# Attention on 128 chosen rows, in four slabs of four heads, with unread matrix products on TensorE in three waits

## Chip, core and metric

One core of one Trainium2 chip runs the whole program in one launch. The metric is the time on the device in microseconds, given as the median of several executions. "Before" was run three times.

## What is computed

Four sublayers in a row, each `x = x + layernorm(f(layernorm(x)))`, on x of 2 x 2048 tokens with 128 features, float32: a state-space mixer, a mixture of 12 experts, a linear recurrence, and the one that this change is about. That last sublayer scores every token, takes the 64 best tokens of each of the two sequences, runs attention and a gated feed-forward on these 128 rows alone, and writes them back; the other tokens go through unchanged ahead of the layer norm. Cut to what matters:

```python
_, idx = jax.lax.top_k(x @ w_router, CAP)              # CAP 64
x_sel = jnp.take_along_axis(x, idx[:, :, None], axis=1)
qkv = (rmsnorm(x_sel, g1) @ W_qkv.T).reshape(Bq, CAP, 3, H, HD)   # H 16, HD 8
att = softmax(where(mask, -inf, einsum('bqhd,bkhd->bhqk', q, k) / sqrt(HD)))
o = jnp.einsum('bhqk,bkhd->bqhd', att, v)
x_attn = o @ W_out.T
h2 = rmsnorm(x_sel + x_attn, g2)
out = x.at[..., idx].set(x_sel + x_attn + (silu(h2 @ W1.T) * (h2 @ W2.T)) @ W3.T)
```

## The kernel before

The program is written out engine by engine, each engine with its own list of instructions and waits on semaphores. There is no scheduler: what stands in an engine's list runs in that order. The first three sublayers work on 32 tiles of 128 tokens. At the end of the third, VectorE picks the 64 best tokens of each sequence, a chain of small DMAs on SyncE's queue and GpSimd's (lines 532 to 537 and 662) turns them into row numbers, and GpSimd's indirect DMA of line 665 gathers the 128 rows into XS. All other rows of the output have been computed by then, and their stores are under way.

From there on the block on the chosen rows runs, once, with one tile of 128 rows (64 of each sequence; a mask `amask` keeps the sequences and the later tokens apart). Its order is set by four counters: `s_vd` (steps of VectorE), `s_pd` (products of TensorE), `s_ad` (steps of ScalarE), and `s_dve`, on which VectorE's `settle()` waits for its own earlier results. The steps, with their lines:

- VectorE waits for the gather, `row_norm` and `rms` give the normalised rows HN (1349 to 1351). Each has a square root on ScalarE in the middle (1397).
- TensorE transposes HN (1934), ScalarE copies the result as hT (1668). TensorE makes q, k and v from it, in this order (1936 to 1938), into three PSUM tiles, and ScalarE copies all three (1670, 1672, 1674).
- All 16 heads of 8 features are done at once: VectorE multiplies kT, repeated 16 times, by a head mask into kM of 128x2048 (1354). TensorE multiplies it by qT in four products of 512 columns (1942), which gives the scores of four heads each.
- VectorE adds the mask to each of the four (1358), then takes the maximum of all 16 heads in one instruction of 2048 columns (1363) and subtracts it in one (1365). ScalarE takes the exponential of all in one (1676). VectorE sums it up (1367).
- TensorE transposes the 16 matrices (1947), four to a PSUM tile; ScalarE evicts each tile (1679); TensorE multiplies each head's matrix by its part of v (1951). VectorE scales by the reciprocal sums into O (1372).
- O is transposed (1955), copied (1681) and projected (1957); the sum XA with the normalised rows (1376), `rms` again, transposed (1959), copied (1684), the two feed-forward products (1963, 1965), silu on ScalarE (1687), the product (1381), the third projection (1969), the sum (1383), `row_norm` (1385), the last sum (1386), and GpSimd scatters the 128 rows into the output (668).

The order on TensorE between k and the exponential, word for word:

```python
pe.wait_ge(s_vd, 2)
pe.wait_ge(s_ad, 4)
for i in range(4):
    pe.matmul(PB[i][:, :], qT[:, :], kM[:, i * 512:(i + 1) * 512], start=True, stop=True).then_inc(s_pd, 1)
pe.wait_ge(s_ad, 5)
```

Of the kernel before, what the change touches and what calls it, by code (L numbers as in the profile page):

```python
# [16 lines left out]
ALU = mybir.AluOpType  # L17
# [3 lines left out]
P = 128  # L21
# [51 lines left out]
def build(nc, u, mixer_w, later_w, wup, wdown, bias_up, bias_down, out):  # L73
    with ExitStack() as ctx:
# [176 lines left out]
        kT = tail(P)  # L251
# [155 lines left out]
        tw3 = tw[:, :].rearrange("p (t k) -> p t k", k=TOPK)  # L407

# [134 lines left out]
        def _(pool):  # L543
# [122 lines left out]
            pool.wait_ge(s_vd, 9)  # L666
# [5 lines left out]
        def _(v):  # L672
# [666 lines left out]
            def rms(dst, src):  # L1339
# [12 lines left out]
            v.wait_ge(s_ad, 3)  # L1352
            kM3 = kM.rearrange("p (h k) -> p h k", h=AH)
            vstep(v.tensor_tensor(kM3, kT[:, :].unsqueeze(1).broadcast_to([P, AH, P]),
                                  hmask[:, :].unsqueeze(2).broadcast_to([P, AH, P]), ALU.mult))
            for i in range(4):
                v.wait_ge(s_pd, 4 + i + 1)
                step(v.tensor_tensor(SM[:, i * 512:(i + 1) * 512].rearrange("p (h k) -> p h k", h=4),
                                     PB[i][:, :].rearrange("p (h k) -> p h k", h=4),
                                     amask[:, :].unsqueeze(1).broadcast_to([P, 4, P]), ALU.add))  # L1360
            settle()
            SM3 = SM.rearrange("p (h k) -> p h k", h=AH)
            step(v.tensor_reduce(mx[:, :], SM3, AX.X, ALU.max))
            settle()
            vstep(v.tensor_tensor(SM3, SM3, mx[:, :].unsqueeze(2).broadcast_to([P, AH, P]), ALU.subtract))
            v.wait_ge(s_ad, 5)
            step(v.tensor_reduce(sm[:, :], SM3, AX.X, ALU.add))
# [11 lines left out]
            for i in range(3):  # L1379
                v.wait_ge(s_ad, 12 + i)  # L1380
                vstep(v.tensor_tensor(gg[i][0:FC[i], :], u1[i][0:FC[i], :], PB[4][0:FC[i], i * P:(i + 1) * P], ALU.mult))
# [5 lines left out]
            assert vd[0] == 9, vd  # L1387
# [3 lines left out]
        def _(act):  # L1391
# [277 lines left out]
            act.wait_ge(s_pd, 2)  # L1669
            act.copy(qT[:, :], PB[1][:, 0:P]).then_inc(s_ad, 1)  # L1670
            act.wait_ge(s_pd, 3)
            act.copy(kT[:, :], PB[2][:, 0:P]).then_inc(s_ad, 1)
            act.wait_ge(s_pd, 4)
            act.copy(vv[:, :], PB[3][:, 0:P]).then_inc(s_ad, 1)
            act.wait_ge(s_vd, 3)
            act.activation(SM, SM, ACT.Exp, scale=float(HD) ** -0.5).then_inc(s_ad, 1)
            for i in range(4):
                act.wait_ge(s_pd, 8 + i + 1)
                act.copy(PT[:, i * 512:(i + 1) * 512], PB[i][:, :]).then_inc(s_ad, 1)
            act.wait_ge(s_pd, 14)  # L1680
# [11 lines left out]
        def _(pe):  # L1692
# [239 lines left out]

            pe.wait_ge(s_vd, 1)
            pe.transpose(PB[0][:, 0:P], HN[:, :], ident[:, :]).then_inc(s_pd, 1)
            pe.wait_ge(s_ad, 1)
            pe.matmul(PB[1][:, 0:P], wl("wqkv", 0, D), hT[:, :], start=True, stop=True).then_inc(s_pd, 1)
            pe.matmul(PB[2][:, 0:P], wl("wqkv", D, 2 * D), hT[:, :], start=True, stop=True).then_inc(s_pd, 1)
            pe.matmul(PB[3][:, 0:P], hT[:, :], wl("wqkv", 2 * D, 3 * D), start=True, stop=True).then_inc(s_pd, 1)
            pe.wait_ge(s_vd, 2)
            pe.wait_ge(s_ad, 4)  # L1940
            for i in range(4):
                pe.matmul(PB[i][:, :], qT[:, :], kM[:, i * 512:(i + 1) * 512], start=True, stop=True).then_inc(s_pd, 1)
            pe.wait_ge(s_ad, 5)
            for i in range(4):
# [4 lines left out]
            for h in range(AH):  # L1949
                pe.wait_ge(s_ad, 6 + h // 4)  # L1950
                m = pe.matmul(PB[4][:, h * HD:(h + 1) * HD], PT[:, h * P:(h + 1) * P], vv[:, h * HD:(h + 1) * HD],
                              start=True, stop=True)
# [78 lines left out]
```

## Time and profile before

| | us |
|---|---|
| median of 3 runs (lowest, highest) | 803.7 (800.75, 810.54) |
| the profiled execution | 803.79 |
| its span on the core | 802.1 |
| TensorE, VectorE, ScalarE, GpSimd busy in it | 483.5, 477.8, 371.1, 254.1 |
| mean granted TensorE clock | 0.782 of full speed |

The profile is of one execution. A timeline gives each instruction's start and length and, in brackets, how long its engine had been idle and what ended that; PE is the matrix product on TensorE, PEld its weight load, DVE VectorE, ACT ScalarE, POOL GpSimd. [...]

### The profile page before, as it was taken

The numbers are of one execution on the slowest core, as the hardware profiler recorded it, in microseconds if no ns is written. First come the engines' busy times: TensorE is split into PE (matmuls) and PEld (weight loads), VectorE is DVE, ScalarE is ACT, GpSimd is POOL, SyncE is SP. The second block draws the span as 40 slices with busy tenths as digits, with TensorE's granted clock in tenths as the row PEclk, the third lists the DMA queues.
The fourth block names the chain that finished last, engine by engine and source line by source line (L and its number), as shares of the span: only waits on it lengthen the run. The fifth ranks groups of instructions, "written<-read, shape, count | busy, mean of one in ns | idle before, by whom it ended". The sixth has DMA issues, their size and how long they took to land.

```text
span 802.1 us, 13727 instructions
## 1 busy us (share of the span) xinstructions
PE 483.5 (60%) x3100; PEld 395.4 (49%) x3101; DVE 477.8 (60%) x1504; ACT 371.1 (46%) x923; POOL 254.1 (32%) x282
## 2 busy tenths in 40 slices
PE   1847999988776050699999988888620022200252
PEld 1724566655556040599999988877310011100142
DVE  4038877798615626244444466666596975888351
ACT  4544566669462340355555554458740039330122
POOL 2001222324310777777100077600487500000000
PEclk9996799999675555699999999999955557555575
DMA  9621212322025111333222244321112301030000
GB/s 308 265 61 34 65 44 54 64 50 43 14 103 212 43 53 49 102 118 115 82 65 64 70 111 110 106 58 35 40 36 53 95 0 39 13 98 8 4 1 4
DMA packets 65721, 57.96 MB, mean 72 GB/s; under 512 B 8452, under 2 KB 52580, under 8 KB 65668
## 3 DMA queue, kind: packets, MB, share of 16 engines
q1 hardware_dynamic: 43876, 37.54, 15.9%
q0 software_dynamic: 6240, 12.73, 5.4%
q10 hardware_dynamic: 15552, 7.08, 3.1%
q8 instruction: 21, 0.34, 0.2%
q14 instruction: 32, 0.26, 0.1%
HBM read 30.46 MB, written 24.74 MB: 69 GB/s over the span
## 4 chain that ended last, share of the span: by engine, by line
PE 41%; DVE 18%; issue 14%; POOL 13%; ACT 7%; DMA 3%; ACTq 1%; SPq 0%; DVEq 0%; POOLq 0%
PE PB L1884 10%; PE PB L1871 10%; POOL F L646 7%; POOL slots_x L635 6%; PE PB L1738 4%; ACT A L1404 3%; DVE st L693 2%; PE PB L1793 2%; DVE F L819 2%; PE PB L1715 2%; PE PB L1791 2%; PE PB L1770 2%; PE PB L1758 1%; PE PB L1754 1%; PE PB L1780 1%
## 5 line engine op out<-in xcount | busy, mean ns | idle before, releaser
L1579 ACT ACTIVATE HB<-PB,bup 128x128 f32<-128x128 f32 x432 | 123.0, 370 | 96.2 <-PE PB L1871 62.4
L646 POOL DMA_INDIRECT F<-slots_y,posu x96 | 99.9, 1040 | 151.5 <-DMA slots_y<-YT 122.9
L1871 PE MATMUL PB<-XGT,WUB 128*128 128x128 f32 x864 | 118.1, 281 | 15.1 <-DVE WUB L1093 14.7
L1884 PE MATMUL PB<-F,HB 128*128 x864 | 120.0, 282 | 0.6 <-DVE YT L1103 0.5
L1871 PEld LDWEIGHTS PB<-XGT,WUB 128*128 128x128 f32 x864 | 106.5, 194 | 19.7 <-DVE WUB L1093 18.4
L635 POOL DMA_INDIRECT slots_x<-A,posu x96 | 94.7, 987 | 52.0 <-issue 29.0
L1884 PEld LDWEIGHTS PB<-F,HB 128*128 128x128 f32 x864 | 104.7, 191 | 4.0 <-issue 2.6
L1093 DVE COPY WUB<-F 128x512 f32 x108 | 47.4, 439 | 61.6 <-PE PB L1871 38.3
L1706 PE MATMUL PB<-ident,A 128*128 128x128 f32 x80 | 18.4, 384 | 107.0 <-ACT A L1404 107.0
L1706 PEld LDWEIGHTS PB<-ident,A 128*128 128x128 f32 x80 | 13.1, 197 | 112.1 <-ACT A L1404 97.3
L819 DVE SCALAR_TENSOR_TENSOR F<-F,WM 128x512 f32<-128x512 f32 x72 | 60.8, 847 | 1.7
L1103 DVE TENSOR_TENSOR YT<-PB,bdown 128x128 f32<-128x128 f32 x108 | 31.5, 291 | 48.5 <-PE PB L1884 40.3
L601 POOL TENSOR_TENSOR F<-F 128x128 f32<-128x128 f32 x32 | 20.4, 646 | 114.8 <-DMA F<-F 62.2
L1738 PE MATMUL PB<-T,WM 128*128 128x512 f32 x80 | 48.8, 728 | 1.3 <-DVE dt L780 1.3
L1862 PE MATMUL PB<-ident,XG 128*128 128x128 f32 x108 | 30.1, 281 | 25.5 <-DMA XG<-slots_x 25.5
L611 POOL TENSOR_TENSOR F<-F 128x512 f32<-128x512 f32 x16 | 22.7, 1442 | 68.4 <-DVE F L860 45.8
L1095 DVE COPY XGT<-PB 128x128 f32<-128x128 f32 x108 | 30.6, 283 | 10.5 <-PE PB L1862 10.5
L1770 PEld LDWEIGHTS PB<-F 128*128 128x128 f32 x128 | 21.2, 220 | 22.3 <-issue 22.2
L1927 PE MATMUL PB<-ident,F 128*128 128x128 f32 x32 | 8.9, 434 | 38.0 <-DVE F L1219 38.0
L693 DVE BATCH_NORM_STATS2 st<-X 128x6 f32<-128x128 f32 x128 | 26.0, 277 | 7.7 <-DMA X<-u 7.1
L1397 ACT ACTIVATE SD<-VR 128x16 f32<-128x16 f32 x14 | 3.0, 214 | 57.4 <-DVE VR L723 42.0
L1404 ACT ACTIVATE A<-X,NB,RS 128x128 f32<-128x128 f32 x72 | 28.8, 482 | 1.6 <-DVE NB L711 1.6
(322 smaller groups left out, 959.9 us busy)
## 6 DMA issues: line engine op xcount, KB each, us to landing
slots_x<-zt SPq DMA_DIRECT2D x3, 2304.0 KB, 18.7
XG<-slots_x SPq DMA_DIRECT2D x108, 64.0 KB
slots_y<-YT ACTq DMA_DIRECT2D x108, 64.0 KB
F<-dec_rows SPq DMA_DIRECT2D x16, 258.0 KB, 3.1
F<-wup SPq DMA_DIRECT2D x4, 768.0 KB, 9.0
F<-wdown SPq DMA_DIRECT2D x4, 768.0 KB, 10.5
F<-dec_rows SPq DMA_DIRECT2D x32, 64.5 KB, 3.3
X<-u SPq DMA_DIRECT2D x8, 256.0 KB, 5.1
```

Source lines behind the costliest of these rows:

```text
L635: pool.indirect_dma_start(slots_x, bass.IndirectOffsetOnAxis(posu[:, c:c + 1], 0), NX[:, t * D:(t + 1) * D], None).then_inc(s_sx[h], 16)
L646: pool.indirect_dma_start(RG[:, (t * TOPK + k) * D:(t * TOPK + k + 1) * D], None, slots_y[0:made * P, :], bass.IndirectOffsetOnAxis(posu[: ...
L693: v.bn_stats(st6[:, t * 6:t * 6 + 6], src[:, t * D:(t + 1) * D]).then_inc(s_stat, 1)
L819: v.scalar_tensor_tensor(o, i, wm("conv_w", 4 * j + k, 4 * j + k + 1), o, ALU.mult, ALU.add).then_inc(s_conv, 1)
L1093: v.tensor_copy(WUB[i % 2][:, :], WU[:, bass.ds(e * HID, HID)]).then_inc(s_wb, 1)
L1103: v.tensor_tensor(YT[i][:, :], PB[6 + i % 2][:, 0:D], bdown[:, bass.ds(e * D, D)], ALU.add).then_inc(s_ye, 1)
L1404: i = act.activation(dst[:, t * D:(t + 1) * D], src[:, t * D:(t + 1) * D], ACT.Identity, scale=scale[:, t:t + 1], bias=offset[:, t:t + 1])
L1579: m = act.activation(HB[i % 3][:, c * P:(c + 1) * P], PB[2 + i % 3][:, c * P:(c + 1) * P], ACT.Gelu, bias=bup[:, bass.ds(e * HC + c, 1)])
L1738: pe.matmul(into[:, :], wm("win", c, c + P), T[:, g * GW:(g + 1) * GW], start=True, stop=True).then_inc(s_in, 1)
L1770: pe.matmul(YP[h][:, tok], XT[q][:, h * P:(h + 1) * P], MB[q][:, h, :], start=True, stop=False)
L1871: m = pe.matmul(PB[2 + i % 3][:, c * P:(c + 1) * P], WUB[i % 2][:, c * P:(c + 1) * P], XGT[i % 2][:, :], start=True, stop=True)
L1884: m = pe.matmul(b, HB[i % 3][:, c * P:(c + 1) * P], WD[:, bass.ds(e * HID + c * D, D)], start=(c == 0), stop=(c == HC - 1))
```

## The change

The block is done in four slabs of four heads. kM, scores, mask, maximum, subtraction, exponential, transposes, eviction and weighing go slab by slab, so that the engines work on different slabs. TensorE makes k first, then q, then v, and VectorE reads k from PSUM in place of ScalarE's copy kT, which is gone. ScalarE's exponentials and evictions, and TensorE's transposes and weighing products, are interleaved by hand. A new helper, `keep_busy(n)`, issues n products of the identity with itself into PSUM columns that nobody reads: nine once the gather has landed (TensorE waits for the same semaphore as VectorE), four behind the scores, four behind the output projection. Some semaphore counts change with it. Nothing outside the block changes.

```diff
@@ -405,6 @@
+        EXPS, EVICTED = [4, 5, 7, 9], [6, 8, 10, 11]
...
@@ -1349,22 +1350,27 @@
             v.wait_ge(s_gat, 16)
             row_norm(XN[:, :], XS[:, :], LN_EPS)
             rms(HN[:, :], XN[:, :])
-            v.wait_ge(s_ad, 3)
-            kM3 = kM.rearrange("p (h k) -> p h k", h=AH)
-            vstep(v.tensor_tensor(kM3, kT[:, :].unsqueeze(1).broadcast_to([P, AH, P]),
-                                  hmask[:, :].unsqueeze(2).broadcast_to([P, AH, P]), ALU.mult))
+            HS = 4
+
+            def slab(x, i):
+                return x[:, i * 512:(i + 1) * 512].rearrange("p (h k) -> p h k", h=HS)
+
+            v.wait_ge(s_pd, 2)
             for i in range(4):
+                vstep(v.tensor_tensor(slab(kM, i), PB[6][:, 0:P].unsqueeze(1).broadcast_to([P, HS, P]),
+                                hmask[:, i * HS:(i + 1) * HS].unsqueeze(2).broadcast_to([P, HS, P]), ALU.mult))
+            for i in range(4):
+                m = mx[:, i * HS:(i + 1) * HS]
                 v.wait_ge(s_pd, 4 + i + 1)
-                step(v.tensor_tensor(SM[:, i * 512:(i + 1) * 512].rearrange("p (h k) -> p h k", h=4),
-                                     PB[i][:, :].rearrange("p (h k) -> p h k", h=4),
-                                     amask[:, :].unsqueeze(1).broadcast_to([P, 4, P]), ALU.add))
-            settle()
-            SM3 = SM.rearrange("p (h k) -> p h k", h=AH)
-            step(v.tensor_reduce(mx[:, :], SM3, AX.X, ALU.max))
-            settle()
-            vstep(v.tensor_tensor(SM3, SM3, mx[:, :].unsqueeze(2).broadcast_to([P, AH, P]), ALU.subtract))
-            v.wait_ge(s_ad, 5)
-            step(v.tensor_reduce(sm[:, :], SM3, AX.X, ALU.add))
+                step(v.tensor_tensor(slab(SM, i), PB[i][:, :].rearrange("p (h k) -> p h k", h=HS),
+                                     amask[:, :].unsqueeze(1).broadcast_to([P, HS, P]), ALU.add))
+                settle()
+                step(v.tensor_reduce(m, slab(SM, i), AX.X, ALU.max))
+                settle()
+                vstep(v.tensor_tensor(slab(SM, i), slab(SM, i), m.unsqueeze(2).broadcast_to([P, HS, P]), ALU.subtract))
+            for i in range(4):
+                v.wait_ge(s_ad, EXPS[i])
+                step(v.tensor_reduce(sm[:, i * HS:(i + 1) * HS], slab(SM, i), AX.X, ALU.add))
             settle()
             step(v.reciprocal(sm[:, :], sm[:, :]))
             settle()
@@ -1377,14 +1383,14 @@
             settle()
             rms(HN[:, :], XA[:, :])
             for i in range(3):
-                v.wait_ge(s_ad, 12 + i)
+                v.wait_ge(s_ad, 14 + i)
                 vstep(v.tensor_tensor(gg[i][0:FC[i], :], u1[i][0:FC[i], :], PB[4][0:FC[i], i * P:(i + 1) * P], ALU.mult))
             v.wait_ge(s_pd, 18)
             step(v.tensor_tensor(PR[:, :], XA[:, :], PB[5][:, 0:D], ALU.add))
             settle()
             row_norm(PR[:, :], PR[:, :], LN_EPS)
             vstep(v.tensor_tensor(PR[:, :], PR[:, :], XS[:, :], ALU.add))
-            assert vd[0] == 9, vd
+            assert vd[0] == 15, vd
 
 
         @block.scalar
@@ -1666,17 +1672,28 @@
             sqrt(c1[1][:, 1:2], c1[0][:, 5:6])
             act.wait_ge(s_pd, 1)
             act.activation(hT[:, :], PB[0][:, 0:P], ACT.Copy, scale=wl("g1")).then_inc(s_ad, 1)
-            act.wait_ge(s_pd, 2)
-            act.copy(qT[:, :], PB[1][:, 0:P]).then_inc(s_ad, 1)
             act.wait_ge(s_pd, 3)
-            act.copy(kT[:, :], PB[2][:, 0:P]).then_inc(s_ad, 1)
+            act.copy(qT[:, :], PB[5][:, 0:P]).then_inc(s_ad, 1)
             act.wait_ge(s_pd, 4)
-            act.copy(vv[:, :], PB[3][:, 0:P]).then_inc(s_ad, 1)
-            act.wait_ge(s_vd, 3)
-            act.activation(SM, SM, ACT.Exp, scale=float(HD) ** -0.5).then_inc(s_ad, 1)
-            for i in range(4):
+            act.copy(vv[:, :], PB[7][:, 0:P]).then_inc(s_ad, 1)
+
+            def exponentials(i):
+                act.wait_ge(s_vd, 6 + i)
+                x = SM[:, i * 512:(i + 1) * 512]
+                act.activation(x, x, ACT.Exp, scale=float(HD) ** -0.5).then_inc(s_ad, 1)
+
+            def evict_p(i):
                 act.wait_ge(s_pd, 8 + i + 1)
                 act.copy(PT[:, i * 512:(i + 1) * 512], PB[i][:, :]).then_inc(s_ad, 1)
+
+            exponentials(0)
+            exponentials(1)
+            evict_p(0)
+            exponentials(2)
+            evict_p(1)
+            exponentials(3)
+            evict_p(2)
+            evict_p(3)
             act.wait_ge(s_pd, 14)
             act.copy(OT[:, :], PB[5][:, 0:P]).then_inc(s_ad, 1)
             sqrt(c1[1][:, 1:2], c1[0][:, 5:6])
@@ -1930,34 +1947,56 @@
             pe.wait_ge(s_sc, 2)
             pe.transpose(PB[2][0:TILES, 0:P], sc[:, :], ident[:, :]).then_inc(s_sct, 1)
 
+            def keep_busy(n):
+
+                for _ in range(n):
+                    pe.matmul(PB[4][:, 0:P], ident[:, :], ident[:, :], start=True, stop=True)
+
+            pe.wait_ge(s_gat, 16)
+            keep_busy(9)
             pe.wait_ge(s_vd, 1)
             pe.transpose(PB[0][:, 0:P], HN[:, :], ident[:, :]).then_inc(s_pd, 1)
             pe.wait_ge(s_ad, 1)
-            pe.matmul(PB[1][:, 0:P], wl("wqkv", 0, D), hT[:, :], start=True, stop=True).then_inc(s_pd, 1)
-            pe.matmul(PB[2][:, 0:P], wl("wqkv", D, 2 * D), hT[:, :], start=True, stop=True).then_inc(s_pd, 1)
-            pe.matmul(PB[3][:, 0:P], hT[:, :], wl("wqkv", 2 * D, 3 * D), start=True, stop=True).then_inc(s_pd, 1)
-            pe.wait_ge(s_vd, 2)
-            pe.wait_ge(s_ad, 4)
+            pe.matmul(PB[6][:, 0:P], wl("wqkv", D, 2 * D), hT[:, :], start=True, stop=True).then_inc(s_pd, 1)
+            pe.matmul(PB[5][:, 0:P], wl("wqkv", 0, D), hT[:, :], start=True, stop=True).then_inc(s_pd, 1)
+            pe.matmul(PB[7][:, 0:P], hT[:, :], wl("wqkv", 2 * D, 3 * D), start=True, stop=True).then_inc(s_pd, 1)
+            pe.wait_ge(s_ad, 2)
             for i in range(4):
+                pe.wait_ge(s_vd, 2 + i)
                 pe.matmul(PB[i][:, :], qT[:, :], kM[:, i * 512:(i + 1) * 512], start=True, stop=True).then_inc(s_pd, 1)
-            pe.wait_ge(s_ad, 5)
-            for i in range(4):
+            keep_busy(4)
+
+            def transpose_p(i):
+                pe.wait_ge(s_ad, EXPS[i])
                 for h in range(4):
                     k = 4 * i + h
                     m = pe.transpose(PB[i][:, h * P:(h + 1) * P], SM[:, k * P:(k + 1) * P], ident[:, :])
                 m.then_inc(s_pd, 1)
-            for h in range(AH):
-                pe.wait_ge(s_ad, 6 + h // 4)
-                m = pe.matmul(PB[4][:, h * HD:(h + 1) * HD], PT[:, h * P:(h + 1) * P], vv[:, h * HD:(h + 1) * HD],
-                              start=True, stop=True)
-            m.then_inc(s_pd, 1)
-            pe.wait_ge(s_vd, 4)
+
+            def weigh(i):
+                pe.wait_ge(s_ad, EVICTED[i])
+                for h in range(4 * i, 4 * i + 4):
+                    m = pe.matmul(PB[4][:, h * HD:(h + 1) * HD], PT[:, h * P:(h + 1) * P], vv[:, h * HD:(h + 1) * HD],
+                                  start=True, stop=True)
+                if i == 3:
+                    m.then_inc(s_pd, 1)
+
+            transpose_p(0)
+            transpose_p(1)
+            weigh(0)
+            transpose_p(2)
+            weigh(1)
+            transpose_p(3)
+            weigh(2)
+            weigh(3)
+            pe.wait_ge(s_vd, 10)
             pe.transpose(PB[5][:, 0:P], O[:, :], ident[:, :]).then_inc(s_pd, 1)
-            pe.wait_ge(s_ad, 10)
+            pe.wait_ge(s_ad, 12)
             pe.matmul(PB[5][:, 0:D], OT[:, :], wl("wo"), start=True, stop=True).then_inc(s_pd, 1)
-            pe.wait_ge(s_vd, 5)
+            keep_busy(4)
+            pe.wait_ge(s_vd, 11)
             pe.transpose(PB[0][:, 0:P], HN[:, :], ident[:, :]).then_inc(s_pd, 1)
-            pe.wait_ge(s_ad, 11)
+            pe.wait_ge(s_ad, 13)
             at = [0, 128, 256]
             for i in range(3):
                 pe.matmul(PB[3][0:FC[i], i * P:(i + 1) * P], wl("w1", at[i], at[i] + FC[i]), hT[:, :], start=True, stop=True)
@@ -1965,7 +2004,7 @@
                 m = pe.matmul(PB[4][0:FC[i], i * P:(i + 1) * P], wl("w2", at[i], at[i] + FC[i]), hT[:, :], start=True, stop=True)
             m.then_inc(s_pd, 1)
             for i in range(3):
-                pe.wait_ge(s_vd, 6 + i)
+                pe.wait_ge(s_vd, 12 + i)
                 m = pe.matmul(PB[5][:, 0:D], gg[i][0:FC[i], :], wl("w3", i * D, (i + 1) * D, rows=FC[i]),
                               start=(i == 0), stop=(i == 2))
             m.then_inc(s_pd, 1)
```

## Rows read from the trace of the kernel before

**Rows 1.** The page: span and instructions, then the ending chain by engine.
```profile
span 802.1 us, 13727 instructions
...
PE 41%; DVE 18%; issue 14%; POOL 13%; ACT 7%; DMA 3%; ACTq 1%; SPq 0%; DVEq 0%; POOLq 0%
```

**Rows 2.** Timeline, gather to kM: start us, us, engine, line, op, out<-in, count, [idle before <-releaser].
```profile
751.90 0.29 DVE L1327 BATCH_NORM_STATS2 st<-F 128x6 f32<-128x128 f32 x1 [7.39 <-DMA F<-x_scratch,idx]
...
754.72 0.29 DVE L1347 TENSOR_SCALAR F<-F,c 128x128 f32<-128x128 f32 x1
...
755.57 0.37 ACT L1668 ACTIVATE F<-PB,WL 128x128 f32<-128x128 f32 x1 [1.09 <-PE PB L1934]
...
755.99 0.80 PE L1936 MATMUL PB<-F,WL 128*128 128x128 f32 x2 [0.46 <-ACT F L1668]
...
756.58 0.64 PE L1937 MATMUL PB<-F,WL 128*128 128x128 f32 x2
...
757.01 0.63 PE L1938 MATMUL PB<-WL,F 128*128 128x128 f32 x2
757.25 0.27 ACT L1672 COPY F<-PB 128x128 f32<-128x128 f32 x1 [0.16 <-PE PB L1937]
757.55 2.29 DVE L1354 TENSOR_TENSOR F<-F,hmask 128x2048 f32<-128x2048 f32 x1 [2.55 <-ACT F L1672]
```

**Rows 3.** Timeline, scores to O, same columns.
```profile
759.90 5.22 PE L1942 MATMUL PB<-F 128*128 128x512 f32 x8 [2.26 <-DVE F L1354]
...
762.01 0.69 DVE L1358 TENSOR_TENSOR F<-PB,amask 128x512 f32<-128x512 f32 x1 [2.17 <-PE PB L1942]
...
765.89 2.29 DVE L1363 TENSOR_REDUCE mx<-F 128x16 f32<-128x2048 f32 x1
768.21 2.29 DVE L1365 TENSOR_TENSOR F<-F,mx 128x2048 f32<-128x2048 f32 x1
770.53 1.91 ACT L1676 ACTIVATE F<-F 128x2048 f32<-128x2048 f32 x1 [11.29 <-DVE F L1365]
...
772.50 3.67 PE L1947 MATMUL PB<-ident,F 128*128 128x128 f32 x16 [7.37 <-ACT F L1676]
773.65 0.59 ACT L1679 COPY F<-PB 128x512 f32<-128x512 f32 x1 [1.20 <-PE PB L1947]
...
775.96 3.98 PE L1951 MATMUL PB<-F 128*128 128x8 f32 x32
...
780.04 0.29 DVE L1372 TENSOR_TENSOR F<-PB,sm 128x128 f32<-128x128 f32 x1 [5.00 <-PE PB L1951]
```

**Rows 4.** Timeline, output projection to scatter, same columns.
```profile
782.05 0.29 DVE L1376 TENSOR_TENSOR F<-F,PB 128x128 f32<-128x128 f32 x1 [1.72 <-PE PB L1957]
...
783.99 0.47 PE L1959 MATMUL PB<-ident,F 128*128 128x128 f32 x1 [1.97 <-DVE F L1347]
...
784.92 1.65 PE L1963 MATMUL PB<-F,WL 128*128 128x128 f32 x6 [0.46 <-ACT F L1684]
...
788.54 1.65 PE L1969 MATMUL PB<-WL,F 128*128 128x128 f32 x6 [0.69 <-DVE F L1381]
...
792.67 1.00 POOL L668 DMA_INDIRECT out<-F,idx  x1 [42.39 <-DVE F L1386]
```

**Rows 5.** Groups of instructions, 700 to 802.1 us: busy us, mean ns.
```profile
L753 DVE TENSOR_TENSOR X<-X,A 128x512 f32<-128x512 f32 x3 | 1.9, 687 | 0.0
```

**Rows 6.** Windows: us, busy of PE, PEld, DVE, ACT, POOL, PEclk, DMA share, GB/s.
```profile
750.00:752.00 2.00, 0.00 (x0) 0.00 (x0) 0.10 (x1) 0.00 (x0) 0.28 (x1) 0.50 0.13 33
...
762.00:764.00 2.00, 2.00 (x4) 0.82 (x4) 1.25 (x2) 0.00 (x0) 0.00 (x0) 0.75 0.00 0
...
776.00:778.00 2.00, 2.00 (x17) 2.00 (x17) 0.00 (x0) 0.59 (x1) 0.00 (x0) 0.83 0.03 8
...
786.00:788.00 2.00, 1.85 (x9) 1.48 (x7) 0.00 (x0) 0.28 (x2) 0.00 (x0) 0.50 0.00 0
```

**Rows 7.** The page: costliest groups, the expert layer's down projection.
```profile
L1884 PE MATMUL PB<-F,HB 128*128 x864 | 120.0, 282 | 0.6 <-DVE YT L1103 0.5
```

More of the change, by code:

```diff
@@ L250, in build @@
         qT = tail(P)
-        kT = tail(P)
         vv = tail(P)
@@ L665, in _ @@
             pool.indirect_dma_start(XS[:, :], None, x3_dram, bass.IndirectOffsetOnAxis(idx[:, :], 0)).then_inc(s_gat, 16)
-            pool.wait_ge(s_vd, 9)
+            pool.wait_ge(s_vd, 15)
             pool.wait_ge(s_st, 16 * GROUPS)
```

## The prediction, made before the result was known

> **What bounds the kernel now.** I read the page first, for the span and for the engines' shares of the chain that ended last [rows 1]. TensorE has 41% of that chain, but nearly all of it lies in stages that the change leaves alone, so a share says nothing here. What counts is the one stretch that the diff touches: the block on the 128 chosen rows, from the landing of the gathered rows to the scatter. I read it in the timeline, instruction by instruction [rows 2, 3, 4]. It starts at 751.90 us and its last vector result goes to the scatter at 792.67 [rows 2, 4]. In it one engine works at a time: every start is some 0.03 to 0.1 us behind the end of what it needed. So the block is a chain of latencies, each microsecond taken off it comes off the span, and each one put on it goes on the span. The granted clock was read last, in windows [rows 6].
>
> The chain, marked off by its own times: normalised rows HN ready at 755.01; transposed; hT copied 755.57 to 755.94; q, k, v products from 755.99, results every 0.43 us, q's 0.84 after the start, so that k's is read at 757.25; kT copied by 757.52; kM 757.55 to 759.84 [rows 2]. Scores from 759.90, the first read by VectorE at 762.01, four mask adds, then from 765.89 maximum and subtraction, 2.29 us each, which end at 770.50; one exponential 1.91 us, to 772.44; sixteen transposes from 772.50, the first four evicted from 773.65; the 32 weighing matmuls from 775.96; O at 780.04 [rows 3]. From the gather to O it is 28.14 us. From O to the scatter it is 12.63 us more [rows 3, 4].
>
> **First part: nine unread products ahead of the first transpose.** TensorE waits for the same gather as VectorE, so they start at about 751.9, and HN is ready at 755.01: 3.1 us of cover. One product is two records; successive ones came 0.43 us apart (k at 756.58, v at 757.01) [rows 2], at the low clock: it was 0.50 in 750 to 752 and went up only in 762 to 764 [rows 6]. [...] hT's copy then starts at 756.37 and not at 755.57: **0.80 us lost**. The other bound: with the clock at 1.00 a score matmul took half as long (0.43 us a record after the clock rose, 0.85 before), so nine would cost 1.9 us and lie under the cover, loss 0. I take 0.80, as the clock is 0.50 when they start, and under the scores, which ran from 759.90, it did not rise at once either.
>
> **Second part: k first, and read from PSUM.** Before, k's result was second in line (+0.43) and was copied by ScalarE (0.27 and 0.03 handing over). Now VectorE reads it directly: 0.72 us off. From hT at 756.74, products from 756.79, k ready at 757.63 if the clock is low. kM is made in four slabs of 512 columns. No row has such a slab; the nearest is the mask add, also PSUM and a broadcast operand, 0.69 us for 128x512 [rows 3], and independent ones follow each other at (1.90 - 0.69)/2 = 0.61 us [rows 5]. So slab 0 ends at 758.32, and the scores start at 758.38, not at 759.90. q's copy ends at 757.63 + 0.43 + 0.27 = 758.33, just in time. The four slabs hold VectorE to about 760.1.
>
> **Third part: mask, maximum, subtraction slab by slab.** The scores are four products of 512 columns, 0.85 us apart at the high clock, 1.71 at the low (5.22 us in all before, part low, part high). First result 2.11 us after the start before [rows 3], about 1.2 at the high clock, that is 759.6: VectorE is the later one, at 760.1. Per slab: add 0.69, 0.03 to settle, maximum 0.69, 0.03, subtraction 0.69, and the next slab's add follows 0.61 after the subtraction began: 2.05 us a slab. (All three cost the same at 2048 columns, 2.29, so I give them the same at 512.) Last subtraction ends at 760.1 + 3 x 2.05 + 2.13 = 768.4. Before it was 770.5: the splitting itself gains nothing on VectorE (8.3 us against 8.49 from first score to last subtraction); the 2.1 us come from starting earlier.
>
> **Fourth part: exponential, transposes, evictions, weighing overlap.** An exponential of 512 columns: copies from PSUM took 0.59 for 512 [rows 3] and 0.27 for 128 [rows 2], 0.83 ns a column, so 1.91 - 1536 x 0.83 ns = 0.63 us. The last one runs 768.4 to 769.0 (before: 772.44). ScalarE is in order, exp 0, exp 1, evict 0, exp 2, evict 1, exp 3; each has finished before the next slab's subtraction, so nothing queued behind its waits is late. On TensorE, transposes of slab 3 start at 769.1, end 769.95, read at 769.1 + 1.15 = 770.25, evicted by 770.85. Weighing of slabs 2 and 3 follows: 16 records at 0.12 us (32 in 3.98) and 0.25 for the last: 769.95 + 2.1 = **772.1 for O, against 780.04: 7.9 us less**. VectorE's four sums (0.61 apart) and the reciprocal end near 771.1, a microsecond before that.
>
> **Other edits.** Four unread products behind the scores: 0.85 us high or 1.7 low, from 761.8. At the high clock they end at 762.6, ahead of exp 0 (762.9): covered by VectorE's first slab. Without that cover they hold the transposes (below). Four behind the output projection: its result was read at 782.05 and the next transpose came at 783.99 [rows 4]; the products' last result comes 1.7 us after the first, at 783.76 on that scale: nothing lost by 0.2 us. A gain of 0 to 1.9 us if they bring the clock up for the feed-forward products: twelve records from 784.92, 2.9 us at 0.43 a pair and the last result, and six from 788.54, 1.65 us [rows 4]; half of the 4.6 us less the 0.4 us in which the last results come out gives the 1.9. Through the feed-forward products of before it stayed at 0.50 [rows 6]; I take 0. Semaphore counts and the removed kT tile cost nothing: no engine waits on a different event by them.
>
> Sum: 803.8 (the profiled execution's own time, its span 802.1 and 1.7 around it, 0.1 above the median of the runs) - 7.9 = **795.8 us**.
>
> [...]
>
> **Rivals.**
> *A, the clock stays low throughout* (unread products too thin, or dropped again in a gap). First score at 760.5, scores and four unread products hold TensorE until 758.4 + 6.83 + 1.71 = 766.9. Exp 0 is done at 763.3, so the transposes wait until then, 3.6 us, evict 0 stands ahead of exp 2 in ScalarE's order and stops it until 768.7; exp 3 ends at 770.6, transposes of slab 3 run 771.5 to 772.35, weighing of two slabs, O at 774.4: 5.6 us less, **798.2 us**. For it: the block starts low, and the transposes come in bursts of four. Against: nine products in a row follow each other as the scores did under which it rose. 0.15.
> *B, the clock is high from the first transposes to the end*: first loss nearly gone (0.8), k 0.3 earlier, slab 3 0.4, feed-forward up to 1.9: up to 3.4 more, **about 793**. For it: 17 products more in the waits. Against: rows 6 as above. 0.15.
> *C, slower side: the unread products do not stream.* All write the same PSUM columns. If each waited for the one before to drain, it would cost the 0.84 us of a first result, not 0.43: 9 x 0.41 = 3.7 us at the front, 1.65 behind the scores, 1.4 past the cover of the output projection, on top of A: -5.6 + 6.7 = +1.1, **804.9 us**. It ends above before from about 0.77 us a product on: 17 x (0.77 - 0.43), less 0.2 of cover, is 5.6. Against it: the down projections write four times to the same columns, 864 records in 120.0 us, 0.14 each [rows 7]. 0.03.
> *D, the change doesn't bring what it does for VectorE: small pieces cost more there than a mask add does*: a slab kM at up to twice 0.69 and settling twice as dear give back 2 to 3 us, **798 to 799**. Against: adding, maximum and subtraction have one price by length [rows 3]. 0.07.
>
> **Numbers.** Forecast 0.60; A 0.15, B 0.15, D 0.07, C 0.03. Its own terms (0.8 us at the front, 0.4 at slab 3) give 794.6 to 796.6. The three runs before stretch from 3 below to 7 above their median, so the range takes B's and A's ends and some of that: 790.5 to 801.5. A measurement of this kernel tells about 2% from no change, 16 us, twice the whole gain: faster 0.04 (B with scatter), slower 0.02 (C with scatter), within 0.94.
>
> **What the profile after would show.** Unread products at 752 to 756 and the first transpose 0.7 us behind HN; the clock up between 755 and 759; VectorE busy without a break from k's result to the fourth subtraction, 2.05 us a slab; O about 20.2 us behind the gather; 12.6 us from O to the scatter. Wrong would be: transposes waiting on TensorE's own queue (A), exponentials held behind an eviction, table loads between exponential and copy (there was none before [rows 3]), a slab over 2.3 us.

## The result, and the profile after

| | before | after |
|---|---|---|
| median of 20 runs (lowest, highest), us | 808.34 (800.75, 815.86) | 799.28 (795.7, 805.06) |
| ratio to before, 95% interval | | 0.9916 (0.9892 to 0.994) |
| span of the profiled execution, us | 802.1 | 798.4 |
| from the gather's landing to O, us | 28.14 | 21.62 |
| from O to the scatter | 12.63 | 12.62 |
| the whole stretch, gather to scatter | 40.77 | 34.24 |

The changed kernel is 0.84% faster. The ratio counts fast runs alone, as some runs of the kernel before fell into a slower state, and so it stands above the ratio of the two medians (0.9888). Its interval, applied to 808 us, is 4.8 to 8.7 us; the stretch that the change touches became 6.53 us shorter. The spans differ by only 3.7 us, because the gather landed 2.9 us later in this execution (754.82 against 751.90 in [rows 2]): the stages ahead of it, which the diff leaves alone, differ by more than that between executions. So the stretch is read from its own start. The page of after, its first line and the ending chain by engine, shows as little of the cause as before [rows 1]:

```profile
span 798.4 us, 13809 instructions
...
PE 44%; DVE 16%; issue 13%; POOL 13%; ACT 7%; DMA 3%; ACTq 1%; SPq 0%; DVEq 0%; POOLq 0%
```

The timeline of after from the gather to the second slab's mask add (start us, us, engine, line, op, out<-in, count, [idle before <-what ended it]); it answers to [rows 2] and the head of [rows 3]:

```profile
754.82 0.29 DVE L1328 BATCH_NORM_STATS2 st<-F 128x6 f32<-128x128 f32 x1 [7.35 <-DMA F<-x_scratch,idx]
...
754.84 4.21 PE L1953 MATMUL PB<-ident 128*128 128x128 f32 x18 [38.99 <-DMA F<-x_scratch,idx]
...
757.64 0.29 DVE L1348 TENSOR_SCALAR F<-F,c 128x128 f32<-128x128 f32 x1
...
759.26 0.37 ACT L1674 ACTIVATE F<-PB,WL 128x128 f32<-128x128 f32 x1 [1.85 <-PE PB L1958]
...
760.21 2.48 DVE L1360 TENSOR_TENSOR F<-PB,hmask 128x512 f32<-128x512 f32 x4 [2.28 <-PE PB L1960]
...
761.05 3.67 PE L1966 MATMUL PB<-F 128*128 128x512 f32 x8 [0.43 <-ACT F L1678]
...
762.61 0.68 DVE L1365 TENSOR_TENSOR F<-PB,amask 128x512 f32<-128x512 f32 x1
...
764.66 0.68 DVE L1365 TENSOR_TENSOR F<-PB,amask 128x512 f32<-128x512 f32 x1
```

The unread products (L1953, nine products in 18 records) fill TensorE from 754.84 for 4.21 us; the normalised rows are ready at 757.93 (757.64 + 0.29), but hT's copy starts at 759.26, 4.44 us after the gather and not 3.67 as in [rows 2]. VectorE takes k from PSUM at 760.21 and its first mask add comes at 762.61, 7.79 us after the gather (before: 10.11, [rows 2, 3]). The next slab's add is 2.05 us behind it.

The same view, from the transposes of slab 1 to the scatter; it answers to [rows 3, 4]:

```profile
767.50 0.66 PE L1973 MATMUL PB<-ident,F 128*128 128x128 f32 x4 [1.39 <-ACT F L1683]
...
770.19 0.69 DVE L1370 TENSOR_TENSOR F<-F,mx 128x512 f32<-128x512 f32 x1
...
770.92 0.63 ACT L1683 ACTIVATE F<-F 128x512 f32<-128x512 f32 x1 [0.94 <-DVE F L1370]
...
771.82 0.90 PEld L1973 LDWEIGHTS PB<-ident,F 128*128 128x128 f32 x4
772.03 1.09 PE L1973 MATMUL PB<-ident,F 128*128 128x128 f32 x4
...
772.91 3.42 PE L1979 MATMUL PB<-F 128*128 128x8 f32 x16
...
776.44 0.29 DVE L1378 TENSOR_TENSOR F<-PB,sm 128x128 f32<-128x128 f32 x1 [2.90 <-PE PB L1979]
...
778.45 0.29 DVE L1382 TENSOR_TENSOR F<-F,PB 128x128 f32<-128x128 f32 x1 [1.72 <-PE PB L1995]
...
780.38 0.47 PE L1998 MATMUL PB<-ident,F 128*128 128x128 f32 x1 [0.26 <-DVE F L1348]
...
781.31 1.65 PE L2002 MATMUL PB<-F,WL 128*128 128x128 f32 x6 [0.46 <-ACT F L1701]
...
789.06 1.00 POOL L669 DMA_INDIRECT out<-F,idx  x1 [35.81 <-DVE F L1392]
```

The last exponential ends at 771.55, but the transposes of slab 3 begin only with the weight load at 771.82. The sixteen weighing records after them (two for each of the eight heads of slabs 2 and 3) take 3.42 us, and O comes at 776.44, with VectorE idle for 2.90 us before it.

The windows of after (us, busy of PE, PEld, DVE, ACT, POOL, PEclk as a share of full speed, DMA share, GB/s), which answer to [rows 6]:

```profile
757.00:759.00 2.00, 2.00 (x11) 1.87 (x10) 0.60 (x3) 0.20 (x1) 0.00 (x0) 0.50 0.00 0
759.00:761.00 2.00, 1.16 (x8) 0.74 (x6) 0.79 (x2) 0.92 (x4) 0.00 (x0) 0.99 0.00 0
...
767.00:769.00 2.00, 1.50 (x12) 1.39 (x12) 1.93 (x4) 1.06 (x3) 0.00 (x0) 1.00 0.03 8
769.00:771.00 2.00, 1.48 (x9) 1.45 (x8) 1.93 (x4) 1.06 (x3) 0.00 (x0) 0.57 0.00 0
771.00:773.00 2.00, 2.00 (x12) 2.00 (x12) 2.00 (x4) 1.02 (x2) 0.00 (x0) 0.50 0.00 0
...
782.00:784.00 2.00, 2.00 (x11) 1.88 (x10) 0.00 (x0) 0.56 (x1) 0.00 (x0) 0.50 0.00 0
```

The clock goes up at 759 (0.50 before, 0.99 in 759 to 761) and down again in 769 to 771 (0.57), in the middle of the slabs. It is at 0.50 for the whole of the last weighing and for the feed-forward. Windows with the weighing matmuls (L1979) alone (us, busy of PE and of PEld with counts, PEclk, DMA share, GB/s):

```profile
768.00:769.00 1.00, 1.00 (x8) 0.95 (x8) 1.00 0.06 16
770.50:772.10 1.60, 1.60 (x8) 1.58 (x8) 0.50 0.00 0
772.90:776.30 3.40, 3.39 (x16) 3.34 (x16) 0.50 0.00 0
```

The three windows hold eight records at 1.00 (1.0 us), the eight of the next slab at 0.50 (1.6 us within the window, 1.7 in the timeline) and the sixteen last at 0.50 (3.4 us). From one record to the next that is 0.12 and 0.21 us for the same instruction.

### The profile page after: what moved, and what is told of

It reads as the page before. It is cut to its first block, busy times and chain, and to the rows that moved or that the text cites. A ratio compares the mean times of both kernels' runs of the same rounds, so it can differ in the third digit from the quotient of the medians.

```text
span 798.4 us, 13809 instructions
## 1 busy us (share of the span) xinstructions
PE 494.3 (62%) x3134; PEld 405.1 (51%) x3135; DVE 478.8 (60%) x1516; ACT 371.5 (47%) x925; POOL 255.5 (32%) x282
## 4 chain that ended last, share of the span: by engine, by line
PE 44%; DVE 16%; issue 13%; POOL 13%; ACT 7%; DMA 3%; ACTq 1%; SPq 0%; DVEq 0%; POOLq 0%
PE PB L1888 10%; PE PB L1901 10%; POOL F L647 7%; POOL slots_x L636 6%; PE PB L1755 4%; ACT A L1410 3%; DVE st L694 2%; PE PB L1810 2%; PE PB L1808 2%; PE PB L1787 2%; PE PB L1775 2%; PE PB L1732 2%; PE PB L1797 2%; PE PB L1771 2%; DVE F L820 1%
## 5 line engine op out<-in xcount | busy, mean ns | idle before, releaser
L1953 PE MATMUL PB<-ident 128*128 128x128 f32 x34 | 7.2, 391 | 39.0 <-DMA F<-x_scratch,idx 39.0
L853 DVE SCALAR_TENSOR_TENSOR F<-F,PB 128x128 f32<-128x128 f32 x31 | 10.6, 342 | 34.0 <-PE PB L1797 33.9
```

## Experiments

Each stretch below is read from that kernel's own trace, from the first VectorE instruction on the gathered rows to the scatter's start. All are in us; a number with a plus is counted from that first instruction. Kernels without a ratio were executed once.

| kernel | first mask add | O | stretch | ratio to before |
|---|---|---|---|---|
| before | +10.11 | +28.14 | 40.77 | |
| changed | +7.79 | +21.62 | 34.24 | 0.9916 |
| changed, again (e8) | +7.59 | +21.41 | 34.03 | |
| e1: changed, no unread products | +7.85 | +21.67 | 34.30 | 0.9928 (0.988 to 0.9976) |
| e2: before with unread products | +10.41 | +28.45 | 41.07 | 1.0006 (0.9964 to 1.0048) |
| e4: seven in front, not nine | +7.85 | +21.69 | 34.32 | |
| e5: new start only | +7.85 | +25.09 | 37.70 | |
| e3: clock held through the slabs | +7.72 | +19.26 | 31.42 | |
| e6: e3 again | +7.83 | +19.36 | 31.52 | 0.9889 (0.9818 to 0.996) |
| e7: clock held to the end | +7.82 | +19.34 | 29.32 | 0.9835 (0.9759 to 0.9911) |
| e10: e7 again | +7.84 | +19.36 | 29.33 | 0.9892 (0.9838 to 0.9946) |
| e9: e7 without the nine in front | +7.85 | +19.61 | 29.58 | 0.9897 (0.9825 to 0.9969) |

**e1, the changed kernel without any unread product.**

```diff
-            pe.wait_ge(s_gat, 16)
-            keep_busy(9)
...
-            keep_busy(4)
...
-            keep_busy(4)
```

> The changed kernel without any unread product. From the gathered rows' landing to the scatter the kernel before took 40.77 us, the changed one 34.24. Theory (the slabs bring the gain, the unread products next to nothing): the front is 0.7 to 0.8 us shorter, k 0.3 later at the low clock, the scores are hidden behind VectorE's slabs of kM; stretch 33.8 to 34.9 us, and the run within 0.1% of the changed kernel's ratio of 0.992. Rival (the high clock at the start is what pays): the scores at the low clock push every slab back, stretch 36 us or more.

Measured: 34.30 us and 0.9928. Timeline of e1, gather at 759.75:

```profile
763.42 0.37 ACT L1674 ACTIVATE F<-PB,WL 128x128 f32<-128x128 f32 x1 [1.08 <-PE PB L1956]
...
764.67 2.48 DVE L1360 TENSOR_TENSOR F<-PB,hmask 128x512 f32<-128x512 f32 x4 [1.82 <-PE PB L1958]
...
765.51 4.79 PE L1964 MATMUL PB<-F 128*128 128x512 f32 x8
...
767.60 0.69 DVE L1365 TENSOR_TENSOR F<-PB,amask 128x512 f32<-128x512 f32 x1 [0.43 <-PE PB L1964]
...
777.90 3.42 PE L1976 MATMUL PB<-F 128*128 128x8 f32 x16
...
781.42 0.29 DVE L1378 TENSOR_TENSOR F<-PB,sm 128x128 f32<-128x128 f32 x1 [2.89 <-PE PB L1976]
```

hT's copy is back at +3.67, and VectorE takes k at +4.92 (+5.39 in the changed kernel). But the first score, at the low clock (0.50 up to +8.0), comes at +7.85: VectorE waits 0.43 us for it. With the unread products the scores come in time, and it is VectorE that was late, busy with kM until then: +7.79. The two differ by 0.06 us, and so do the stretches. From there the chain is the same, the last weighing with its 3.42 us too. All of this gain is in the slabs and the new start; the three groups of unread products are worth 0.06 us in this pair of traces, and 0.27 against e8, where the clock rose earlier (below).

**e2, the unread products alone, on the kernel before.** The same three `keep_busy` calls, 9, 4 and 4, and nothing else of the change.

> The kernel before with the three groups of unread products (9, 4, 4) and nothing else of the change. Theory: 0.7 us lost ahead of the first transpose, about 0.6 won on q, k, v and 1.6 on the scores at the high clock, the rest as before: stretch 39.0 to 40.3 us (before 40.77), ratio 0.998 to 1.0. Rival (they carry a large part of the gain): stretch under 38 us.

Measured: 41.07 us, 0.3 more than before, ratio 1.0006; the theory's own range (39.0 to 40.3) was missed, on the side away from the rival. Timeline of e2, gather at 763.23:

```profile
769.18 2.29 DVE L1354 TENSOR_TENSOR F<-F,hmask 128x2048 f32<-128x2048 f32 x1 [2.84 <-ACT F L1672]
...
771.53 5.22 PE L1949 MATMUL PB<-F 128*128 128x512 f32 x8 [2.46 <-DVE F L1354]
...
773.64 0.69 DVE L1358 TENSOR_TENSOR F<-PB,amask 128x512 f32<-128x512 f32 x1 [2.17 <-PE PB L1949]
```

Windows of e2, columns as in [rows 6]:

```profile
770.73:771.23 0.50, 0.00 (x0) 0.00 (x0) 0.50 (x1) 0.00 (x0) 0.00 (x0) 0.99 0.00 0
771.23:771.73 0.50, 0.20 (x1) 0.20 (x2) 0.25 (x1) 0.00 (x0) 0.00 (x0) 0.50 0.00 0
```

The high clock (0.92 in the half microsecond from +4.5, 1.00 from +5.0) did shorten q, k and v: from hT's copy to kM it is 1.46 us (767.72 to 769.18) against 1.98 in [rows 2]. But then TensorE stood idle for 2.46 us while VectorE made kM in one piece. By the start of the scores the clock was back at 0.50 (it read 0.99 in the half microsecond from +7.5 and 0.50 from +8.0; the scores start at +8.30), and the first add comes 2.11 us after the start, as before [rows 3]. The expected 1.6 us on the scores did not come; what is left is the 0.8 us of the front less 0.5 won on q, k and v.

**e4, seven unread products in front.**

```diff
-            keep_busy(9)
+            keep_busy(7)
```

> The changed kernel with seven unread products ahead of the first transpose, not nine. Theory (nine hold the first transpose 0.85 us too long at the low clock): it starts within 0.2 us of the end of the normalised rows, and the stretch is 33.5 us, 0.7 less than 34.24. Rival (the clock then rises later and takes it back): 34.0 to 34.6 us.

Measured: 34.32 us. hT's copy starts at +3.68, so seven fit under VectorE's work, as expected. But the clock rose between +7.5 and +8.0 (0.57 in that half microsecond, 0.50 before it, 1.00 after it), not at +4: the rival took it back, and the stretch is that of e1 (34.30). What nine lose at the front (hT's copy at +4.44 and not +3.68) and what they bring behind it come out even within 0.08 us of the stretch (34.24 against 34.32).

**e5, the kernel before with the new start of the attention.** k first, k read from PSUM, kM in four slabs, each score product behind its slab; everything behind the scores as before.

```diff
...
-            v.wait_ge(s_ad, 3)
-            vstep(v.tensor_tensor(kM3, kT[:, :].unsqueeze(1).broadcast_to([P, AH, P]),
-                                  hmask[:, :].unsqueeze(2).broadcast_to([P, AH, P]), ALU.mult))
+            v.wait_ge(s_pd, 2)
+            for i in range(4):
+                vstep(v.tensor_tensor(kM[:, i * 512:(i + 1) * 512].rearrange("p (h k) -> p h k", h=4),
+                                      PB[6][:, 0:P].unsqueeze(1).broadcast_to([P, 4, P]),
+                                      hmask[:, i * 4:(i + 1) * 4].unsqueeze(2).broadcast_to([P, 4, P]), ALU.mult))
...
```

> The kernel before with the new start of the attention alone: k first, VectorE reads it from PSUM in four slabs, each score product behind its slab; mask, maximum, subtraction, exponential, transposes, weighing as before; no unread products. Theory: the scores start 2.2 us earlier (+5.8 us after the gather, not +8.0), the whole stretch is 38.3 to 39.8 us against 40.77, the rest of the gain to 34.3 (4 us and more) belongs to the overlap behind the scores. Rival (the earlier start is nearly all of it): 36 us or less.

Measured: 37.70 us, 3.07 less than before and 0.6 below the theory's range. Timeline of e5, gather at 756.21:

```profile
761.14 2.48 DVE L1353 TENSOR_TENSOR F<-PB,hmask 128x512 f32<-128x512 f32 x4 [1.82 <-PE PB L1934]
...
761.98 4.65 PE L1940 MATMUL PB<-F 128*128 128x512 f32 x8
...
764.06 0.69 DVE L1358 TENSOR_TENSOR F<-PB,amask 128x512 f32<-128x512 f32 x1 [0.44 <-PE PB L1940]
...
764.95 0.69 DVE L1358 TENSOR_TENSOR F<-PB,amask 128x512 f32<-128x512 f32 x1 [0.20 <-PE PB L1940]
...
781.30 0.29 DVE L1372 TENSOR_TENSOR F<-PB,sm 128x128 f32<-128x128 f32 x1 [4.74 <-PE PB L1949]
```

The scores start at +5.77 (expected 5.8, before 8.00). The extra 0.6 came mostly from the clock: it was 0.75 in the half microsecond from +7.5 and 1.00 from +8.0, just as the first score was out (+7.85), and the four mask adds follow each other in 0.89, 0.86 and 0.86 us, where before the second came 1.44 us after the first. With e1 this splits the gain: 3.07 us for the new start, 3.40 (37.70 - 34.30) for the overlap of mask, exponential, transposes and weighing, 0.06 for the unread products. The order of k, the read from PSUM and the slabs of kM were not tried apart, so how the 3.07 us divide among them is not shown.

**e3, unread products between the slabs.** They go into the PSUM tile that k has left.

```diff
...
             transpose_p(0)
+            keep_busy(6, 6)
             transpose_p(1)
             weigh(0)
+            keep_busy(3, 6)
             transpose_p(2)
             weigh(1)
+            keep_busy(3, 6)
             transpose_p(3)
...
```

> The changed kernel with more unread products: six behind the transposes of slab 0, three behind the weighing of slab 0 and three behind that of slab 1, into the PSUM tile that k has left. Theory (the weighing costs 0.21 us a record because the clock is down to 0.50 by then, 0.12 at 1.00): if the clock holds, the sixteen last records take 2.0 us and not 3.4, stretch 32.3 to 33.0 us against 34.24. Rival (the weighing is slow for another cause, such as waiting for evictions): the sixteen records stay over 3 us with the clock at 1.00. If the clock falls all the same, three products at 0.43 us stand before the last transposes and the stretch is 34.5 to 36 us.

Measured: 31.42 us, 2.8 less than the changed kernel and below the expected 32.3. Windows of e3 with the weighing matmuls alone, columns as above:

```profile
767.00:769.00 2.00, 1.04 (x8) 0.97 (x8) 1.00 0.00 0
769.00:771.00 2.00, 1.00 (x8) 0.97 (x8) 1.00 0.00 0
771.00:773.40 2.40, 1.90 (x16) 1.86 (x16) 1.00 0.00 0
```

All 32 records now run at 1.00, the last sixteen in 1.9 us. O comes 2.36 us earlier (+19.26 against +21.62), 1.52 of them from these sixteen (3.42 to 1.90). The rest lies just ahead of them: the weighing of slab 1 no longer holds the transposes of slab 3, and these take 0.60 us and not 1.09. Another 0.46 us come behind O, where the clock was still up (1.00 up to +21.0) for the output projection: its two records take 0.49 us and not 0.80 (O to scatter 12.16). The rival, another cause for the slow weighing, falls: it asked for sixteen records of over 3 us with the clock at 1.00.

**e6, the kernel of e3 again.**

> The kernel of e3_hold_clock again, with times. Theory: whatever the position of the clock's changes in this execution, the last sixteen weighing records take 1.9 to 2.1 us and the stretch is 31.0 to 32.5 us; in the times it stands 0.2 to 0.5% under the changed kernel, ratio to before 0.986 to 0.991. Rival (e3 caught the clock in a lucky position): the clock falls ahead of the weighing, stretch 34 us or more, ratio as the changed kernel's.

Measured: 31.52 us, 0.9889. The interval is too wide to tell this ratio from the changed kernel's. The stretch does tell them apart: it is 0.1 us from e3's and 2.7 us under the changed kernel's.

**e7, and on to the end.** As e3, and unread products in the waits behind the weighing.

```diff
             weigh(3)
+            keep_busy(2, 6)
...
             pe.transpose(PB[5][:, 0:P], O[:, :], ident[:, :]).then_inc(s_pd, 1)
+            keep_busy(2, 6)
...
-            keep_busy(4)
+            keep_busy(7, 6)
...
             pe.transpose(PB[0][:, 0:P], HN[:, :], ident[:, :]).then_inc(s_pd, 1)
+            keep_busy(2, 6)
...
+            keep_busy(3, 6)
```

> The same, and unread products also in the waits behind the weighing: two ahead of O's transpose, two behind it, seven behind the output projection, two behind the next transpose, three behind the feed-forward products. Theory: the clock stays at 1.00 to the end, the feed-forward products take half, O to scatter 10.4 to 11.3 us against 12.62, stretch 29.5 to 30.8 us. Rival (a fall of the clock makes each of them 0.43 us): seven behind the output projection hold the next transpose 1.1 us and two behind it the feed-forward products, O to scatter 13.0 to 14.5 us.

Measured: stretch 29.32 us, O to scatter 9.98, ratio 0.9835. Timeline of e7, O to scatter, then its windows:

```profile
772.95 0.29 DVE L1378 TENSOR_TENSOR F<-PB,sm 128x128 f32<-128x128 f32 x1 [0.59 <-PE PB L1979]
...
776.81 0.37 ACT L1701 ACTIVATE F<-PB,WL 128x128 f32<-128x128 f32 x1 [0.94 <-PE PB L2003]
...
777.23 0.93 PE L2008 MATMUL PB<-F,WL 128*128 128x128 f32 x6
...
779.51 0.94 PE L2015 MATMUL PB<-WL,F 128*128 128x128 f32 x6
780.49 0.29 DVE L1389 TENSOR_TENSOR F<-F,PB 128x128 f32<-128x128 f32 x1 [0.64 <-PE PB L2015]
...
782.93 1.00 POOL L669 DMA_INDIRECT out<-F,idx  x1 [30.89 <-DVE F L1392]
```

```profile
774.00:776.00 2.00, 2.00 (x17) 1.84 (x16) 1.12 (x5) 1.44 (x2) 0.00 (x0) 1.00 0.00 0
...
778.00:780.00 2.00, 1.98 (x18) 1.79 (x17) 0.68 (x3) 1.60 (x5) 0.00 (x0) 1.00 0.00 0
```

Six feed-forward records take 0.93 us, not 1.65. From hT's second copy to the last add it is 3.68 us (776.81 to 780.49) against 5.73 in the changed kernel (780.89 to 786.62): 2.05 us, where the prediction set 1.9 as the most that the clock could give. Output projection and transposes give the other 0.59 of the 2.64.

**e10, the kernel of e7 with more executions, and e9, without the nine products in front.**

> The kernel of e7_hold_all again with more executions. Theory: stretch 29.0 to 29.7 us, O to scatter 10.0 us; 11.4 us off 808 is 1.4%, ratio 0.984 to 0.988. Rival (e7 was a lucky position of the clock): the clock falls before the feed-forward products, stretch over 31 us.

> The kernel of e7_hold_all without the nine products ahead of the first transpose. Theory (the nine are neutral: what they hold back at the front they give back on k and the first score, and the scores raise the clock by themselves): the first mask add starts within 0.1 us of 7.82 us after the gather, stretch 29.2 to 29.8 us against 29.32. Rival (the clock, once late, misses the slabs and the fillers there run at 0.43 us each): stretch 31 us or more.

Measured: e10 29.33 us and 0.9892, a little above the expected 0.984 to 0.988, which its interval holds; e9 29.58 us and 0.9897. In e9 hT's copy is at +3.67 and the first add at +7.85: up to there the nine in front make no difference. Over the stretch they are worth 0.25 us in this kernel, as e9's O comes that much behind e10's: its scores, part of them at the low clock (0.50 up to +8.0, 0.75 in the half microsecond after it), keep TensorE 4.90 us and not 3.67, the transposes of slab 0 begin at 769.75, 0.74 us behind their exponential, and those of slab 3 still 0.38 behind theirs (0.15 in e10), so that the fillers here do hold something up. e7 and e10 are one kernel, and both beat the changed one by 4.9 us in the stretch; the intervals of their ratios still overlap that of the changed kernel. It is the shortest stretch found.

**e8, the changed kernel again.**

> The changed kernel once more, for the scatter between executions. Theory (the stretch from the gather to the scatter is set by the chain alone, the scatter of the whole time comes from the stages ahead of it): stretch 33.9 to 34.6 us with the weighing again at 0.21 us a record, while the rest of the span differs from 764.2 by up to 8 us. Rival (the clock's position sets it): stretch under 33.5 or over 35 us.

Measured: 34.03 us, and the last sixteen weighing records take 3.42 us again; the rest of the span is 761.7 us against 764.2. The 0.21 us less lie in front: the clock rose between +3.5 and +4.0 (0.69 in that half microsecond), in the first trace between +4.0 and +4.5 (0.77), hT's copy starts at +4.24 and not at +4.44, and the first mask add at +7.59 and not at +7.79. Over the traces of e1 to e5 and e8 the rest ran from 761.7 to 772.6 us. The block differed by 0.2 us between the two traces of the changed kernel, so the scatter of the whole time comes mostly from the rest.

## Why the prediction came out as it did

The forecast was 7.9 us less, ratio 0.990, with 795.8 us from a base of 803.8. Measured were 6.5 us in the stretch, ratio 0.9916, 799.3 us. That the block is one chain, and that slabs let its engines overlap, was right. Two steps failed. One is a term of the sum: the weighing of slabs 2 and 3, set at 16 records of 0.12 us, took 3.42 us. The other is the step on what a measurement can tell, which held a gain of this size to be too small to tell from none. The ratio's interval, 4.8 to 8.7 us, holds the forecast 7.9 too; it is the traces that show the sum too large, with 6.53 us and, in e8, 6.74.

The 799.3 us lie 3.5 above the forecast. Some 1.4 of them are the weighing's, the rest came with the base, which three runs had put at 803.7 and twenty put at 808.3. Point by point:

- **The block is a bare chain, and a microsecond there is one of the run.** Right: the stretch lost 6.53 us, and the ratio's interval holds it.
- **Nine products, 0.80 us lost at the front.** The rows give 0.82: the first result 0.84 us after the start, eight more 0.43 apart and 0.21 for the transpose put hT's copy at 756.39 (751.90 + 0.84 + 8 x 0.43 + 0.21) against 755.57. Measured 0.77 (hT's copy at +4.44 against +3.67). A clock that is up in time for k, 0.3 us, was left with rival B; it was up (0.99 in 759 to 761), and kM started at +5.39, not +5.73.
- **kM slabs at 0.69, 2.5 us for four, scores behind VectorE.** Measured 2.48 us, and VectorE was indeed the later one in the changed kernel. First add +7.79, forecast +8.2.
- **2.05 us a slab, exponential 0.63.** Both as measured, to the digit. The price of a piece of 512 columns, 0.69 us, was that of the mask add, and it held for the products from PSUM, the maximum and the subtraction alike (0.68 to 0.69 in the mean of four each). Rival D falls.
- **Transposes of slab 3 behind the exponential.** Here an early start was lost: VectorE was done 0.45 us early, but the weighing of slab 1, at the low clock (0.50, 1.71 us), held TensorE until 772.2, so that the transposes gained nothing. The 0.4 us at slab 3, in the range and in rival B, are a term that no row of before shows; in the changed kernel four transposes took 0.66 us at 1.00 (slab 1) and 1.09 at 0.50 (slab 3), 0.43 apart.
- **Weighing: 16 records at 0.12 us.** This is the term that failed. The row it came from, 32 records in 3.98 us [rows 3], was mostly taken at the high clock, which rose in 776 to 778 (0.83 in the mean) [rows 6]. The sum set slab 3's four transposes at 0.85 us, the pace of the sixteen that ran ahead of that rise, and the weighing right behind them at the pace after it. Measured 3.42 us against about 2.0, which is the 1.4 us by which O came later than forecast (+21.62 against +20.2). In e3, with the clock at 1.00, the sixteen take 1.90 us. A weight load of these products lasts 191 ns in the mean at 1.00 (the first eight) and 333 ns at 0.50 (the last sixteen), so here the load follows the clock.
- **Four products behind the scores are covered, four behind the output projection cost nothing and give nothing.** Right: exponential 0 was followed by its transposes at once, and O to scatter is 12.62 against 12.63.
- **Rival A** (low throughout) had one half right: the clock was low from the middle of the slabs on (0.57 in 769 to 771, 0.50 after it), and the transposes of slab 3 did wait on TensorE's own queue, 0.3 us. That its 5.6 us lie nearer to 6.5 than the forecast does is luck: in A it is the first scores that hold everything back, and they were never in the way. **Rival B**, the high clock to the end, came only with the products that e7 adds, 11.4 us off the stretch where B had up to 11.3. **Rival C** falls: 18 records ran in 4.21 us, 0.23 each, so the products stream.
- **What a measurement can tell.** This is the other step that failed. The prediction set it at 2%, twice the gain, and gave 0.94 to a time that cannot be told from before. With 20 executions of each kernel the interval came to about 0.25% on either side, so a gain of 0.84% is clear, though it is within 2%.

On the transposes and the clock: the changed kernel's clock fell while they came in bursts of four (0.57 in 769 to 771), but in e5 it rose again behind sixteen in a row (they start at +17.8; 0.60 in the half microsecond from +21.0, 1.00 from +21.5), as in [rows 6] (0.83 in 776 to 778).

## What to carry to other kernels

Cut a serial chain of three engines into slabs, and price the small pieces from two lengths of the same form; that part can be told to a few hundredths. Before pricing a TensorE step from a row, look at the clock of that row and at the clock that the new order leaves for it, weight loads included (here a weighing record cost 0.12 us at 1.00 and 0.21 at 0.50). Unread products paid here where they kept an already high clock up to a dense stretch on the path (2.8 us and 2.1 us); ahead of a step that another engine bounds they brought 0.06 and 0.27 us (e1 against the two traces of the changed kernel), and without the slabs they lost 0.3 us (e2).

## What the hardware showed that was not expected

- Weighing matmuls of 8 columns cost 0.21 us a record at 0.50 and 0.12 at 1.00, although their own columns are few; their weight loads, 128 columns each, last 333 and 191 ns.
- The clock fell in the changed kernel although TensorE was never idle for more than 1.39 us between the scores and the fall: its longest idle time ended at 767.50, and the clock read 0.97 in the half microsecond from 768.82 and 0.50 after it. What it did there were bursts of four transposes and eight weighing records. With unread products in between it stayed at 1.00 (e3, to the end of the weighing at +19.15). In e5 it fell without any idle time: it was 0.81 in the half microsecond from +24.5 and 0.50 from +25.0, while TensorE was busy from the first transpose at +17.8 to the last weighing record at +24.98, from +21.5 on with weighing records alone.
- The clock was lost in a short wait: in e2 it went up between +4.5 and +5.0 (0.92) and was at 0.50 from +8.0, 0.3 us before the scores that it was meant for; TensorE had been idle since +5.84.
- Behind the same nine unread products in front the clock rose at different times: between +3.5 and +4.0 in e8 (0.69 in that half microsecond), between +4.0 and +4.5 in the changed kernel, e3 and e6 (0.77, 0.89, 0.62), between +4.5 and +5.0 in e2, e7 and e10 (0.92, 0.95, 0.56). The first mask add came with it, at +7.59 in e8 and at +7.84 in e10.
